# Attention maxima of the first half in fp32, GpSimd splits and a tiled projection in a four-layer kernel

## The chip, the cores and the metric

The kernel runs on one core of one Trainium2 chip. The metric is the device time of one execution in microseconds (us), median of three runs.

## The reference

The input is `x` (4 images, 32 channels, 32x32 pixels). Four layers follow one another. Each is a residual step on a group-normalised input (one group per channel):

- layer 0: a 3x3 convolution with linear and quadratic features,
- layer 1: a 3x3 convolution with padded edges,
- layer 2: one step of a convolutional attention cell, the long part,
- layer 3: a Hartley transform, a product per frequency, and the transform back.

What matters here is layer 2:

```python
xin = jnp.einsum('nchw,oc->nohw', x, W_in) + b_in[None, :, None, None]
...
q = _conv(query, Wq[idx], 'SAME').reshape(n, HEADS, HC, -1)
k = _conv(token, Wk[idx], 'VALID').reshape(n, HEADS, HC, -1)
v = _conv(token, Wv[idx], 'VALID').reshape(n, HEADS, HC, -1)
w = jax.nn.softmax(jnp.einsum('nhcq,nhcd->nhqd', q, k), axis=-1)
a = jnp.einsum('nhcd,nhqd->nhcq', v, w).reshape(n, CA, hh, ww)
```

There are 4 images with 4 heads of 8 channels, 1024 queries and 900 keys each. The other three query/token pairs of the cell use a zero state and reduce to constants (gate biases). A projection to gates, tanh and a 1x1 convolution end the layer.

## The kernel before

**Layout.** Partition 32b+c holds channel c of image b. Everything up to the attention runs once, for all images.

**Before the attention.** TensorE (PE) does layer 0 as 432 matmuls on 32x32 tiles (line 998), sums partial results (1011), and, after the second normalisation on VectorE (DVE), copies shifted images (1026) and does layer 1 (1034). While it waits for a normalisation it multiplies zeros, to keep its clock up: `keep_clock` (line 960) with 128 rows in bfloat16, `keep_clock_rows` (969) on four tiles of 9 rows and 128 columns in fp32, `keep_clock_columns` (975) on four tiles of 128 rows and 32 columns.

**Projection and convolutions.** `W_in` is applied by 24 matmuls (line 1048), one per image half n and row shift r, with all 128 rows and 32 columns of the array. ScalarE (ACT, line 607) and DVE (747) copy the results into `xst` by turns. Then PE does the convolutions for keys (two halves), queries (two halves) and values (two halves) with `conv` (1060), and between them the small products that make the gate biases: `win` (1072, after the window sums of DVE at 755 and 759), `a2` (1078: 36 products with one column) and `gb` (1085).

**Splits and the way through memory.** Scores need fp32 accuracy from bfloat16 matmuls. Keys and queries are therefore written as sums of three bfloat16 parts (high, middle, low): ACT makes parts at 612 to 625, DVE the remainders at 764 to 793. A third key range, "diff", holds second-half keys minus first-half keys. SyncE (SP) writes the parts to memory (479, 482) and reads them back stacked, nine products on 72 rows (`kst`, `qst`; 490, 498).

**Attention.** Work is cut into 8 halves s (image b = s mod 4, half e of the queries). For every half the exact row maximum comes first: 16 rows `a` (4 heads by 4 tiles of 128 queries), each with two blocks of 450 keys (`max_block`, line 1110). In halves 0 and 1, and in 6 of 16 rows after that, a row is a pair: ACT takes relu of the "diff" block (646), and one DVE instruction adds it to the "first" block and takes the maximum (841). Else DVE reduces both blocks (846). `split` (818 to 825) and `turn` (1116, 855) write the negated maxima as three rows, and GpSimd (POOL) sends them into `qst` (576). Then 29 score tiles per half (1133) go through exp on ACT (638) and into the product with the values (1151, last keys 1156).

**Order.** `attention_plan` writes the order of PE, ACT, DVE and POOL by hand. All 32 blocks of half 0, its turn and `FIRST_AHEAD` = 18 further blocks come first, in a ring of six PSUM banks. After that each step of 4 scores takes `BLOCKS_PER_STEP` = 4.15 blocks of later halves, in a ring of three banks, and the values of the step before. The blocks come to an end before the eighth half.

## Time and profile before

| what | us |
|---|---|
| median of 3 runs | 339.88 (339.66 to 342.13) |
| the profiled execution | 339.74 |
| its span, first to last instruction | 337.9 |
| PE busy | 311.3 (92%) |
| DVE busy | 208.7 (62%) |
| ACT busy | 178.0 (53%) |
| POOL busy | 33.4 (10%) |
| PE in the chain that ended last | 79% |

The time of an execution holds the span and what lies around it. Stretches are given in us from the start of the span. PEclk is the clock that TensorE was granted: 1.00 is 2.4 GHz and 0.50 is 1.2 GHz. In the records one fp32 matmul stands as two, and a matmul's duration includes the time in which others run beside it.

### The profile page before, as it was taken

How to read it: one execution, taken by the hardware profiler on the slowest of the kernel's cores; microseconds unless marked ns; L12 is line 12 of the kernel's file. 1: busy time of each engine (PE TensorE's matmuls, PEld its weight loads, DVE VectorE, ACT ScalarE, POOL GpSimd, SP SyncE). 2: the span in 40 equal slices, each digit the busy share in tenths (PEclk: the TensorE clock that was granted, in tenths of full speed). 3: DMA queues.
4: the chain of work that ended last, by engine and by line, in shares of the span. 5: the costliest groups of instructions: out<-in, count | busy, mean ns of one | idle time of the engine just before them, and what ended most of it. 6: DMA issues, size and time to landing. Idle time of an engine off the chain costs nothing.

```text
span 337.9 us, 7025 instructions
## 1 busy us (share of the span) xinstructions
PE 311.3 (92%) x2827; PEld 120.5 (36%) x2827; DVE 208.7 (62%) x472; ACT 178.0 (53%) x337; POOL 33.4 (10%) x35
## 2 busy tenths in 40 slices
PE   5999989999988999999999999999999899977793
PEld 1689523234322223323323223322232222423751
DVE  4970362577288337686868878867787221477364
ACT  1100101135185768787887969888788788300400
POOL 6910400000000000100101001010010100000000
PEclk9999978999896569999999999999999999997798
DMA  7000000005650854750000000000000000000001
GB/s 257 31 4 4 2 0 0 3 0 151 161 121 18 157 132 113 278 250 3 2 3 0 3 2 2 0 2 4 2 0 2 2 3 0 0 2 1 4 2 62
DMA packets 3756, 15.05 MB, mean 45 GB/s; under 512 B 804, under 2 KB 1572, under 8 KB 3308
## 3 DMA queue, kind: packets, MB, share of 16 engines
q1 hardware_dynamic: 3468, 14.50, 14.7%
q8 instruction: 22, 0.36, 0.4%
q0 software_dynamic: 256, 0.11, 0.2%
q14 instruction: 10, 0.08, 0.1%
HBM read 12.13 MB, written 2.37 MB: 43 GB/s over the span
## 4 chain that ended last, share of the span: by engine, by line
PE 79%; DVE 12%; issue 4%; ACT 3%; DMA 1%; ACTq 0%; DVEq 0%
PE ps L1151 16%; PE ps L1133 16%; PE ps L1110 15%; PE ps L998 9%; PE ps L1060 3%; PE ps L1254 3%; PE ps L960 2%; PE ps L1048 2%; ACT arena_b L638 2%; PE ps L1156 2%; PE ps L1209 2%; PE ps L1034 2%; PE ps L1026 1%; PE ps L969 1%; DVE arena_a L921 1%
## 5 line engine op out<-in xcount | busy, mean ns | idle before, releaser
L638 ACT ACTIVATE arena_b<-ps 128x512 f32<-128x512 f32 x232 | 125.4, 605 | 32.3 <-PE ps L1133 31.3
L1110 PE MATMUL ps<-arena_a 72*128 72x450 bf16 x256 | 89.3, 378 | 1.4 <-DVE vrest L811 0.8
L1133 PE MATMUL ps<-arena_a 75*128 75x512 bf16 x224 | 86.7, 397 | 0.7 <-ACT arena_b L638 0.3
L846 DVE TENSOR_REDUCE mx<-ps 128x1 f32<-128x450 f32 x120 | 69.3, 618 | 6.8 <-PE ps L1110 5.8
L841 DVE CUSTOM_DVE_ANT_0 sums<-ps,relus 128x450 bf16<-128x450 f32 x68 | 41.3, 626 | 35.7 <-PE ps L1110 29.7
L1151 PE MATMUL ps<-arena_b,vt 128*32 128x512 f32 x448 | 61.4, 621 | 0.7 <-ACT arena_b L638 0.7
L1133 PEld LDWEIGHTS ps<-arena_a 75*128 75x128 bf16 x224 | 21.9, 99 | 72.5 <-ACT arena_b L638 43.9
L646 ACT ACTIVATE relus<-ps 128x450 f32<-128x450 f32 x68 | 37.3, 552 | 7.0 <-PE ps L1110 7.0
L1110 PEld LDWEIGHTS ps<-arena_a 72*128 72x128 bf16 x256 | 24.2, 101 | 36.9 <-DVE mx L841 9.4
L960 PE MATMUL ps<-zeros 128*128 128x512 bf16 x76 | 21.2, 425 | 4.4 <-DMA xa<-x 3.9
L998 PE MATMUL ps<-arena_b,arena_a 32*32 32x512 f32 x720 | 24.6, 610 | 0.0
L998 PEld LDWEIGHTS ps<-arena_b,arena_a 32*32 32x32 f32 x720 | 21.2, 103 | 2.6
L1060 PE MATMUL ps<-arena_b,cst 128*32 128x450 f32 (+1 forms) x144 | 17.5, 616 | 0.0
L597 ACT ACTIVATE arena_b<-ps 128x512 f32<-128x512 f32 x2 | 1.1, 595 | 28.2 <-PE ps L998 28.2
L576 POOL DMA_DIRECT2D arena_a<-mt_sb x8 | 5.2, 646 | 105.0 <-DVE mt_sb L855 105.0
L1151 PEld LDWEIGHTS ps<-arena_b,vt 128*32 128x32 f32 x448 | 8.9, 109 | 18.5 <-ACT arena_b L638 13.4
L704 DVE SCALAR_TENSOR_TENSOR arena_b<-xp 128x1122 f32<-128x1122 f32 (+2 forms) x12 | 14.8, 1316 | 0.0
L960 PEld LDWEIGHTS ps<-zeros 128*128 128x128 bf16 x76 | 7.5, 106 | 17.0 <-issue 10.9
L665 ACT ACTIVATE arena_a<-arena_a,cst 128x1024 f32<-128x1024 f32 x4 | 4.3, 1138 | 17.1 <-DVE arena_a L921 17.1
L583 POOL TENSOR_TENSOR on<-ot,rden 128x512 f32<-128x512 f32 x7 | 7.3, 1038 | 58.7 <-DVE rden L865 58.7
L863 DVE STREAM_TRANSPOSE ot<-ps 128x512 f32<-128x512 f32 x8 | 5.7, 712 | 11.0 <-PE ps L1156 11.0
L1254 PE MATMUL ps<-arena_b,arena_a 128*64 128x64 f32 x256 | 9.2, 245 | 3.5 <-ACT arena_a L665 3.5
(135 smaller groups left out, 240.8 us busy)
## 6 DMA issues: line engine op xcount, KB each, us to landing
arena_b<-wmodes SPq DMA_DIRECT2D x1, 4096.0 KB, 13.3
arena_a<-k_scratch SPq DMA_DIRECT2D x9, 258.4 KB
arena_a<-q_scratch SPq DMA_DIRECT2D x12, 96.0 KB
arena_a<-q_scratch SPq DMA_DIRECT2D x3, 384.0 KB
k_scratch<-arena_b SPq DMA_DIRECT2D x3, 344.5 KB, 3.3
cst<-consts SPq DMA_DIRECT2D x1, 967.5 KB, 7.8
arena_a<-k_scratch SPq DMA_DIRECT2D x6, 129.2 KB
q_scratch<-arena_b SPq DMA_DIRECT2D x6, 128.0 KB, 4.8
```

Of the source, the lines that this page charges most:

```text
L638: nc.scalar.activation(probs[:, n % PRING, :], ps[:, SCORE_RING[n % len(SCORE_RING)], :], ACT.Exp).then_inc(expd, 1)
L646: nc.scalar.activation(relus[:, d % 3, :], ps[:, block_bank(i), 0:KHALF], ACT.Relu).then_inc(max_relu, 1)
L704: nc.vector.scalar_tensor_tensor(maps[:, 1 + m, 0:n], xp[:, 0:n], VOLTERRA_SCALE, xp[:, at:at + n], ALU.mult, ALU.mult).then_inc(map_ready, 1)
L841: nc.vector.tensor_tensor_reduce(out=sums[:, d % 2, :], in0=bank, in1=relus[:, d % 3, :], scale=1.0, scalar=-3.0e38, op0=ALU.add, op1=ALU.max,
L846: nc.vector.tensor_reduce(mx[:, a, e:e + 1], bank, AX.X, ALU.max).then_inc(max_read, 1)
L960: mm(ps[:, bank, :], zeros[:, 0:P], zeros[:, 0:512], start=True, stop=True)
L998: last = mm(ps[column, b, :].rearrange("p (y x) -> p y x", x=W // 2), l0w[row, 2 * r + i, :], window(image, py, px + 16 * e, 0, H, W // 2) ...
L1060: last = mm(ps[32 * b:32 * b + 32, bank + e, 0:ny * cols].rearrange("p (y x) -> p y x", x=cols), weights[:, px, :], window(xst[:, b, :], f ...
L1110: mm(ps[:, block_bank(i), 0:KHALF], qst[0:PAIR_ROWS, e, g, qt * P:(qt + 1) * P], kst[0:PAIR_ROWS, g, at:at + KHALF], start=True, stop=True ...
L1133: last = mm(ps[:, bank, :], kst[0:S_ROWS, g, t * P:(t + 1) * P], qst[0:S_ROWS, e, g, :], start=True, stop=True)
L1151: last = mm(ps[32 * h:32 * h + 32, bank, :], vt[:, t, half % B * HEADS + h, :], probs[:, (n0 + h) % PRING, :], start=(t == 0), stop=False, ...
L1254: last = mm(banks(4 * k2, 4)[64 * jh:64 * jh + 64, 64 * l:64 * l + 64], xv[:, k2, l, jh], wv[:, k2, l, jh], start=True, stop=True)
```

## The change

- **Half 0's maxima in fp32.** Image 0's keys and first query half are kept in fp32 (`kc`, `qc`). Three matmuls with a constant 32x128 matrix (`spread`) put the 8 channels of head h on rows 32h to 32h+7 (`kf`, `qf`). The 32 blocks of half 0 then are fp32 matmuls on 32-row tiles (`first_block`), on five banks. They come in four groups of 8, and between the groups PE does the values' convolution, `a2` and `gb`; the second query half, the values' transposes and half 1's first blocks follow.
- **Low parts on GpSimd.** ACT makes only the high parts. POOL makes the middle and low parts (`low_parts`), three instructions per range. DVE's and ACT's instructions for them go.
- **Projection.** 24 matmuls on 32x32 tiles, in an order in which the four images and three row shifts of a half follow one another.
- **Zeros.** `keep_clock` alone, 11 times and 8 times, in place of the row and column forms.
- **Plan.** `FIRST_AHEAD` 6, `BLOCKS_PER_STEP` 4.4; the key transfers of image 0 in one set.

```diff
-FIRST_AHEAD = 18
-WIDE_AHEAD = 12
-BLOCKS_PER_STEP = 4.15
+FIRST_RING = (0, 1, 2, 3, 4)
+FIRST_AHEAD = 6
+BLOCKS_PER_STEP = 4.4
...
-    for s in range(2 * B):
+    for qt in range(HALF_TILES):
+        for h in range(0, HEADS, 2):
+            for kind in ("diff", "first"):
+                for a in (h * HALF_TILES + qt, (h + 1) * HALF_TILES + qt):
+                    stream.append(("max", i, 0, a, kind))
+                    i += 1
+    stream.append(("split", 0))
...
+    for s in range(1, 2 * B):
...
+    group = 2 * ROWS_OF_MAX // HALF_TILES
+    plan.append(("v", 0, 0))
+    take(group)
+    plan.append(("v", 0, 1))
+    take(group)
+    plan += [("v", 0, 2), ("a2",)]
+    take(group)
+    plan += [("v", 1, 0), ("gb",)]
+    take(group)
+    plan += [("v", 1, 1), ("v", 1, 2), ("vs",)]
+    take(1)
+    plan += [("q1",), ("vt",)]
+    take(FIRST_AHEAD)
...
+            high = (k_high, len(K_RANGES)), (q_high, 1)
+            rest = ((k_split, 3 * len(K_RANGES) - 1), (q_split, 2)), ((k_split, 3 * len(K_RANGES)), (q_split, 3))
+            for s, (k_wait, q_wait) in enumerate((high, *rest)):
+                sp.wait_ge(*k_wait)
                 sp.dma_start(k_dram[:, s].rearrange("c g n -> g c n"), k_parts[:, s, :]).then_inc(kd_written, 16)
-            for s in range(PARTS):
-                sp.wait_ge(q_part[s], 1)
...
-            stack_k(0, 0, HEADS // 2)
+            stack_k(0, 0, HEADS)
             sp.wait_ge(qd_written[0], PARTS * 16)
             stack_q(0, 0, 0, HEADS)
-            stack_k(1, HEADS // 2, HEADS)
-            stack_k(2, HEADS, 2 * HEADS)
+            stack_k(1, HEADS, 2 * HEADS)
             stack_q(1, 0, HEADS, 2 * HEADS)
...
+            def low_parts(whole, res, parts, split, n):
+                nc.gpsimd.tensor_tensor(res, whole, parts(0), ALU.subtract).then_inc(split, 1)
+                pool.wait_ge(split, n + 1)
+                nc.gpsimd.tensor_copy(parts(1), res).then_inc(split, 1)
+                pool.wait_ge(split, n + 2)
+                nc.gpsimd.tensor_tensor(parts(2), res, parts(1), ALU.subtract).then_inc(split, 1)
+            for i, cols in enumerate(K_RANGES):
+                pool.wait_ge(k_high, i + 1)
+                low_parts(kc[:, cols], k_res[:, cols], lambda s: k_parts[:, s, cols], k_split, 3 * i)
...
+            pool.wait_ge(spread_done, 3)
+            low_query(0)
             for item in plan:
-                if item[0] == "turn":
...
+                if item[0] == "vt":
+                    pool.wait_ge(vt_ready, 2 + HEADS)
...
+                    pool.wait_ge(vt_zeroed, 3 + HEADS)
+                    low_query(1)
+                elif item[0] == "turn":
...
+            act.wait_ge(k_done, 1)
+            nc.scalar.activation(kc[:, 0:KHALF], ps[:, 2, 0:KHALF], ACT.Copy).then_inc(kc_act, 1)
+            nc.scalar.activation(k_parts[:, 0, 0:KHALF], ps[:, 2, 0:KHALF], ACT.Copy).then_inc(k_high, 1)
+            act.wait_ge(kc_zeroed, 1)
+            for i in (1, 2):
+                act.wait_ge(kc_dve, i)
+                nc.scalar.activation(k_parts[:, 0, K_RANGES[i]], kc[:, K_RANGES[i]], ACT.Copy).then_inc(k_high, 1)
...
+                nc.scalar.activation(qc[:, half], ps[:, bank, :], ACT.Copy).then_inc(qc_act, 1)
+                nc.scalar.activation(q_parts[:, 0, half], ps[:, bank, :], ACT.Copy).then_inc(q_high, 1)
+            high_query(0, 4)
+            act.wait_ge(spread_done, 1)
+            nc.scalar.activation(kf[:, 0:KHALF], ps[:, 0, 0:KHALF], ACT.Copy).then_inc(first_act, 1)
+            act.wait_ge(spread_done, 3)
+            nc.scalar.activation(qf, ps[:, 2, :], ACT.Copy).then_inc(first_act, 1)
...
+            nc.vector.tensor_scalar(xb[:], xc[:], c_("bout"), None, ALU.add).then_inc(xb_ready, 1)
...
-            keep_clock_rows(3)
+            keep_clock(6, 11)
...
-            keep_clock_columns(6, 1)
-            keep_clock_rows(1)
-            keep_clock_columns(6, 1)
+            keep_clock(6, 8)
...
-            for n in range(2 * B):
-                e, b = divmod(n, B)
+            win = c_("win")
+            for e in range(2):
                 for r in range(3):
-                    last = mm(ps[32 * r:32 * r + 32, (2 + n) % 8, :].rearrange("p (y x) -> p y x", x=W),
-                              c_("win")[:, 32 * b:32 * b + 32],
-                              window(xp, r, 1, 16 * e, 16, W), start=True, stop=True)
-                last.then_inc(xin_done, 1)
...
+                    for b in range(B):
+                        row = slice(32 * b, 32 * b + 32)
+                        n = e * B + b
+                        last = mm(ps[32 * r:32 * r + 32, (2 + n) % 8, :].rearrange("p (y x) -> p y x", x=W),
+                                  win[row, 32 * b:32 * b + 32], window(xp[row], r, 1, 16 * e, 16, W),
+                                  start=True, stop=True)
+                        if r == 2:
+                            last.then_inc(xin_done, 1)
...
-                for e in range(2):
...
+            for e in range(2):
+                pe.wait_ge(xin_act, 2 * (e + 1))
+                pe.wait_ge(xin_dve, 2 * (e + 1))
+                for px in range(3):
+                    last = conv(2 + e, qkv[:, 1], KH, KH, 1, e, px)
+                last.then_inc(k_done, 1)
...
+            pe.wait_ge(xin_ready, 1)
+            for px in range(3):
+                last = conv(4, qkv[:, 0], H, W, 0, 0, px)
+            last.then_inc(q_done, 1)
+            pe.wait_ge(kc_act, 1)
+            mm(ps[:, 0, 0:KHALF], c_("spread", 0, 32), kc[0:32, 0:KHALF], start=True, stop=True).then_inc(spread_done, 1)
+            pe.wait_ge(kc_dve, 2)
+            mm(ps[:, 1, 0:KHALF], c_("spread", 0, 32), kc[0:32, KDIFF:KW], start=True, stop=True).then_inc(spread_done, 1)
+            pe.wait_ge(qc_act, 1)
+            pe.wait_ge(k_high, 1)
+            mm(ps[:, 2, :], c_("spread", 0, 32), qc[0:32, 0:HALF], start=True, stop=True).then_inc(spread_done, 1)
...
+                h, qt = divmod(a, HALF_TILES)
+                row = slice(32 * h, 32 * h + 32)
+                at = {"first": 0, "diff": KHALF}[kind]
+                mm(ps[:, block_bank(i), 0:KHALF], qf[row, qt * P:(qt + 1) * P], kf[row, at:at + KHALF],
+                   start=True, stop=True).then_inc(max_scored, 1)
...
+                if n == 0:
+                    pe.wait_ge(k_in[0], PARTS * 16)
+                    pe.wait_ge(q_in[0], PARTS * 16)
...
-            pe.wait_ge(q_part[2], 2)
-            keep_clock(2, 3)
-            pe.wait_ge(k_in[0], PARTS * 16)
-            pe.wait_ge(q_in[0], PARTS * 16)
-            pe.wait_ge(vt_ready, 2 + HEADS)
...
+                if item[0] == "v":
+                    _, e, px = item
+                    if e == 1 and px == 0:
+                        pe.wait_ge(xin_ready, 2)
...
+                        pe.wait_ge(q_high, 1)
+                        pe.wait_ge(first_act, 2)
+                        pe.wait_ge(first_dve, 1)
+                    first_block(item[1], item[3], item[4])
```

The first place is PE's program from layer 1's end to the first score. Before it reads as follows (line 1048 projection, 1060 convolutions, 1110 blocks of maxima, 1133 scores; `arena_a` holds keys and queries).

```order
L960 MATMUL ps<-zeros 128x512 x7
L969 MATMUL ps<-zeros 128x512 x12
L1026 MATMUL ps<-xp,cst 32x386 x9
...
L1060 MATMUL ps<-arena_b,cst 32x512 x24
L1078 MATMUL ps<-win,cst 32x1 x36
L1060 MATMUL ps<-arena_b,cst 32x450 x24
L1085 MATMUL ps<-a,cst 32x1 x12
L1091 MATMUL ps<-cst,arena_b 128x128 x7
L1096 MATMUL ps<-cst,arena_b 4x128 x4
L960 MATMUL ps<-zeros 128x512 x3
L1110 MATMUL ps<-arena_a 128x450 x36
L1116 MATMUL ps<-ident_b,mparts 48x128
```

After, the same stretch (998 zeros, 1082 convolutions, 1104 to 1109 the spreading matmuls, 1147 the fp32 blocks of half 0, 1116 `a2`, 1124 `gb`, 1167 the turn, 1161 blocks of half 1).

```order
L998 MATMUL ps<-zeros 128x512 x18
L1049 MATMUL ps<-xp,cst 32x386 x9
...
L1109 MATMUL ps<-arena_b,cst 128x512
L1082 MATMUL ps<-arena_b,cst 32x450 x4
L1147 MATMUL ps<-arena_a 128x450 x8
...
L1116 MATMUL ps<-win,cst 32x1 x36
L1147 MATMUL ps<-arena_a 128x450 x8
L1082 MATMUL ps<-arena_b,cst 32x450 x4
L1124 MATMUL ps<-a,cst 32x1 x12
L1147 MATMUL ps<-arena_a 128x450 x8
L1082 MATMUL ps<-arena_b,cst 32x450 x8
L1167 MATMUL ps<-ident_b,mparts 48x128
L1082 MATMUL ps<-arena_b,cst 32x512 x12
```

The blocks of half 0 moved ahead of five sixths of the values' convolution, `a2`, `gb`, half of the queries' convolution and the transposes.

The second place is POOL's program after the last memset of `xst` (585 to 589); before, nothing stood between that memset and the ones of `vt` (615, 618). [...]

```order
L589 MEMSET arena_b 32x4x34
L594 ISA
L594 TENSOR_TENSOR arena_b<-arena_b 128x450
L596 CAST arena_b<-arena_b 128x450
L598 TENSOR_TENSOR arena_b<-arena_b 128x450
...
L598 TENSOR_TENSOR arena_b<-arena_b 128x512
L626 DMA arena_a<-mt_sb 3x16x128
L615 MEMSET vt 128x112
L618 MEMSET vrest 4x4 x4
L594 TENSOR_TENSOR arena_b<-arena_b 128x512
```

Twelve instructions of splitting stand ahead of the first transfer of maxima, and three more ahead of the second.

## Rows read from the trace of the kernel before

**Rows 1.** Busy us per engine by stretch (start:end, length), then PEclk, DMA share, GB/s.
```profile
46.40:53.00 6.60, 6.60 (x29) 1.54 (x22) 1.86 (x7) 1.47 (x3) 0.00 (x0) 0.50 0.00 0
83.70:87.00 3.30, 3.30 (x20) 0.86 (x16) 0.69 (x1) 0.35 (x1) 0.00 (x0) 0.50 0.66 202
93.50:101.00 7.50, 7.16 (x29) 1.90 (x29) 6.37 (x23) 7.04 (x14) 0.61 (x5) 1.00 0.60 128
101.00:104.50 3.50, 2.33 (x9) 0.49 (x7) 3.33 (x16) 2.56 (x5) 0.00 (x0) 0.95 0.00 0
104.50:124.30 19.80, 19.43 (x56) 5.35 (x57) 8.91 (x30) 12.81 (x25) 0.76 (x1) 0.50 0.57 116
139.20:246.40 107.20, 107.20 (x610) 33.19 (x609) 84.29 (x200) 88.68 (x176) 8.36 (x10) 1.00 0.09 37
```

**Rows 2.** Chain of waits, 40 to 64 us: start, duration, what.
```profile
44.23 3.70 PE ps L969 x24
47.93 4.01 PE ps L1026 x18
51.94 1.26 PE ps L960 x3
53.20 5.17 PE ps L1034 x12
```

**Rows 3.** Chain of waits, 62.8 to 93.6 us.
```profile
62.88 6.66 PE ps L1048 x45
...
74.79 0.57 DVE win L759 x3
...
75.79 5.29 PE ps L1060 x48
81.08 2.06 PE ps L1078 x72
...
89.57 0.56 PE ps L1085 x24
...
91.44 0.69 DVE vt L803
...
93.52 0.35 PE ps L1110
```

**Rows 4.** Chain of waits, whole span, the longest pieces.
```profile
8.93 28.95 PE ps L998 x674
...
139.21 0.86 PE ps L1156 x2
```

**Rows 5.** Groups by line and form, 62 to 110 us: busy us, mean ns, idle before.
```profile
L841 DVE CUSTOM_DVE_ANT_0 sums<-ps,relus 128x450 bf16<-128x450 f32 x23 | 13.1, 624 | 2.1 <-PE ps L1110 1.6 <-issue 0.2
L646 ACT ACTIVATE relus<-ps 128x450 f32<-128x450 f32 x24 | 12.9, 546 | 6.8 <-PE ps L1110 6.7
...
L755 DVE TENSOR_REDUCE wsum<-xp 128x32 f32<-128x960 f32 x3 | 3.2, 1129 | 0.0
L747 DVE TENSOR_SCALAR arena_b<-ps,cst 96x512 f32<-96x512 f32 x4 | 3.0, 747 | 5.0 <-PE ps L1048 5.0
```

**Rows 6.** Timeline of PE, 59 to 63 us: start, duration, engine, line, what.
```profile
60.27 1.14 PE L969 MATMUL ps<-zeros 9*128 9x512 f32 x8
```

**Rows 7.** Timeline of SP's queue, 68 to 94 us.
```profile
84.59 2.27 SPq L490 DMA_DIRECT2D arena_a<-k_scratch  x3
```

**Rows 8.** Line 583 on POOL: ns min/median/max, first and last start.
```profile
L583 POOL TENSOR_TENSOR on<-ot,rden x7: 1037/1037/1042, 142.1 to 269.5; 128x512 f32<-128x512 f32 x7
L583 POOLq MODIFY_POOL_CONFIG  x2: 37/37/37, 130.4 to 130.4; - x2
```

**Rows 9.** Timeline of PE, 110 to 128 us.
```profile
110.62 0.63 PE L1133 MATMUL ps<-arena_a 75*128 75x512 bf16 x1
...
127.16 0.38 PE L1133 MATMUL ps<-arena_a 75*128 75x512 bf16 x1
...
127.57 0.38 PE L1133 MATMUL ps<-arena_a 75*128 75x512 bf16 x1
```

More of the change, by code:

```diff
@@ L151, in attention_plan @@
         i += 1
-    for at in [at for at, item in enumerate(stream) if item[0] == "turn"]:
+    for at in [at for at, item in enumerate(stream) if item[0] == "turn" and item[2] > 0]:
         n = min(MOVED, len(stream) - 1 - at)
@@ L359, in build @@
         k_padded = sem("k_padded")
[L360 to L361 removed]
+        q_in = [sem(f"q_in{i}") for i in range(B + 1)]
+        k_in = [sem(f"k_in{b}") for b in range(B)]
+        max_ready = sem("max_ready")
         max_scored = sem("max_scored")
@@ L1053, in conv @@
-            def conv(bank, weights, rows, cols, first, signal):
-                ny = rows // 2
-                for e in range(2):
-                    pe.wait_ge(xin_ready, e + 1)
-                    for px in range(3):
-                        for b in range(B):
-                            last = mm(ps[32 * b:32 * b + 32, bank + e, 0:ny * cols].rearrange("p (y x) -> p y x", x=cols),
-                                      weights[:, px, :],
-                                      window(xst[:, b, :], first, first + px, ny * e, ny, cols),
-                                      start=(px == 0), stop=(px == 2))
-                    last.then_inc(signal, 1)
+                    for b in range(B):
[6 more added lines that the diff above has]
+                            last.then_inc(xin_done, 1)
@@ L1066, in _, with conv @@
+            def conv(bank, weights, rows, cols, first, e, px):
+                ny = rows // 2
+                for b in range(B):
+                    last = mm(ps[32 * b:32 * b + 32, bank, 0:ny * cols].rearrange("p (y x) -> p y x", x=cols),
+                              weights[:, px, :], window(xst[:, b, :], first, first + px, ny * e, ny, cols),
+                              start=(px == 0), stop=(px == 2))
+                return last
             qkv = c_("qkv").rearrange("p (a s o) -> p a s o", a=3, o=32)
@@ L1095, in _ @@
-            for h in range(HEADS):
-                last = mm(ps[32 * h:32 * h + KREST, 1, 3 * P:4 * P], vs[:, DT * P:KEYS], c_("ident"),
-                          start=True, stop=True)
-            last.then_inc(vt_done, 1)
+            for e in range(2):
[4 more added lines that the diff above has]
+                last.then_inc(k_done, 1)
@@ new lines, in gate_biases, with turn_values @@
+            def gate_biases():
+                pe.wait_ge(a2_ready, 1)
+                proj2 = c_("proj2").rearrange("p (s o) -> p s o", o=32)
+                for r in images:
+                    for i in range(3):
+                        last = mm(ps[r, 5, 8 + i:9 + i], proj2[r, i, :], a2[r, :], start=True, stop=True)
+                last.then_inc(gb_done, 1)
+            def turn_values():
+                pe.wait_ge(vs_ready, 1)
+                for t in range(DT):
+                    last = nc.tensor.transpose(ps[:, 6 + t // 4, (t % 4) * P:(t % 4 + 1) * P],
+                                               vs[:, t * P:(t + 1) * P], c_("ident"))
+                    if t == 3:
+                        last.then_inc(vt_done, 1)
+                for h in range(HEADS):
+                    last = mm(ps[32 * h:32 * h + KREST, 7, 3 * P:4 * P], vs[:, DT * P:KEYS], c_("ident"),
+                              start=True, stop=True)
+                last.then_inc(vt_done, 1)
@@ L1101, in max_block @@
             def max_block(i, s, a, kind):
                 before = block_before(i, block_bank(i))
-                if before is not None:
+                if before is None:
+                    pe.wait_ge(q_high, 2)
+                else:
                     pe.wait_ge(*blocks_read[before])
@@ L1353, in layout_consts @@
     put("ident", np.eye(P, dtype=np.float32))
+    spread = np.zeros((HEADS, HC, HEADS, 32), np.float32)
+    for h in range(HEADS):
+        spread[h, :, h, 0:HC] = np.eye(HC, dtype=np.float32)
+    put("spread", spread, 32)
     m = transform_matrix(MODES)
```

308 lines of the change are left out of this document (141 added, 167 removed).

## Prediction

> **What bounds the kernel now.** I read the busy times first: PE is busy 92% of the span and makes 79% of the chain that ended last, so PE's own program is the thing to count. Then I cut the span into stages and read clock, engines and transfers in each [rows 1]; then the chain of waits before the attention [rows 2 to 4]; last the groups and timelines that price single instructions [rows 5 to 9].
>
> The reader should see three regimes in rows 1. From 139.2 to 246.4, five halves, PE has no idle time (107.2 of 107.2), ACT is busy 83% and DVE 79%: a half costs 21.4 us, and PE sets it. From 93.5 to 104.5 half 0's maxima run alone, at DVE's pace. And TensorE runs at 1.2 GHz in three stretches: 46.4 to 53, 83.7 to 87, and 104.5 to 124.3. Before the first it multiplied zeros on 9 rows [rows 2], before the second it did the products with one column at 81.08 [rows 3], before the third it had thin blocks and then about 1.2 us of nothing (2.33 busy of 3.5). The third lies partly under ACT, but it stretches the first half: from the first score at 110.62 [rows 9] to the end of half 0's values at 139.21 [rows 4] are 28.6 us.
>
> In the chain the blocks of half 0 do not wait for memory when they begin: up to 93.52 the chain is projection, convolutions and the small products on PE, and then DVE's copies of the values from 91.44 on [rows 3]. So taking away the trip through memory frees nothing by itself. What can be gained is that half 0's maxima, 9.9 us on DVE with PE 30% idle, share their time with the convolutions.
>
> **Zeros before layer 1.** Twelve fp32 products of 9 rows go, eleven dense ones come. Three dense zeros took 1.26 at 1.2 GHz [rows 2], 0.42 each, so 0.21 at 2.4 GHz: 2.3 us for eleven, which still end before the normalised input that layer 1's copies wait for until 47.9. If the clock stays up, those copies take 2.0 in place of 4.0 us and the three zeros after them 0.6 in place of 1.3: **-2.7**. If it falls as before, 0. A loss by a low clock during the eleven is possible: 4.7 us would end 1.0 later. I take -2.7: the clock fell behind the 9-row form, and rose again after the dense zeros at 51.9. Two small DVE instructions (identity, fill of the maxima) move ahead of layer 1's weights; the image copies on PE cover them.
>
> **Projection and keys.** Before: 24 matmuls in 6.66 us, three tiles beside one another [rows 3]. Twelve tiles of 32x32 can run together. Layer 0 does 432 such matmuls in 28.95 us [rows 4], 67 ns each, so 24 take 1.6 and end 0.85 later (one fp32 pass of 512 columns: 5.17 / 6 [rows 2]). But ACT and DVE must read eight banks, 0.75 us each on DVE [rows 5]; the first half is ready 3.3 us after the start, the second at 4.8. The keys' convolution costs 2.65 x 450/512 = 2.3 per half [rows 3], so it ends 3.3 + 2 x 2.3 + 0.1 = 8.0 after the start. Before, it ended before the sums at 74.79, about 74.6, 11.7 after the start: **-3.7**. In after-times: start 60.2, keys 68.2.
>
> **From the keys to the first fp32 block.** DVE's window sums follow its last copy at 65.0: 3 x 1.13 [rows 5] and 0.6, to 69.0. PE stands 0.8 for them; 0.4 for their product; half of the queries' convolution 2.65, to 72.0. Three spreading matmuls stand alone in the array: 0.86 x 450/512 = 0.76, twice, and 0.86, to 74.4. The copies to `kf` and `qf` cost 0.55 to 0.62 each [rows 5]; the one after the last spread cannot hide: 75.2.
>
> **Half 0's maxima.** A block of 450 columns takes 0.76 on its own rows; four row tiles do run side by side (eight records in 1.14 us [rows 6]). But five banks and the order diff, diff, first, first let only two to three run: d0 and d1 to 0.76; f0, f1, d2 to 1.5; d3 waits for ACT's 0.55 on d0 (1.6 to 2.35); f2 follows d1's relu (2.15 to 2.9); f3 follows DVE's 0.62 on f0 (2.4 to 3.15). So **3.15** per group, 12.6 for four, where DVE alone would need 16 x 0.62 = 9.9. Between them stand four of the six chunks of the values' convolution (each 0.76; the first is done by 75.2, so three count), `a2` with 2.1, `gb` with 0.6 [rows 3]: 75.2 + 12.6 + 2.3 + 2.7 = 92.8. Two more chunks, 94.3, hide most of the split (1.0); turn 95.1; second half of the queries 97.7; transposes 99.1; DVE's copies 2.1 (91.44 to 93.5 [rows 3]), to 100.7. Half 1's six blocks need DVE after that: first score at **102**, 8.6 before 110.62: 2.7 and 3.7 from the terms above, and only 2.2 from the new order.
>
> **Transfers.** The stacked copies begin at 84.59 [rows 7] and moved until about 101 (DMA share 0.00 after it [rows 1]), 16.4 us. POOL's parts decide when they begin now. One two-input POOL instruction of 512 elements is 1.04 us [rows 8], so 0.92 for 450; the cast is not in the trace: between 0.4 and 1.0 by that row, taken 0.55. A range costs 2.4 to 2.9 with waits. Starts at 67.4, 71.2 and 74.0; keys done 76.8, first queries 80.0; SP's stacking from about 80.8; half 1's data at 97.2. Its blocks ask for them at 99.3. So POOL is covered by 2 us; past that each microsecond counts fully.
>
> [...]
>
> **Half 0 and the rest.** Only 6 blocks of half 1 are ahead, where there were 18: 13 relus in place of 7 fall beside the exps. An ACT instruction costs 0.50 (88.68 / 176 [rows 1]) to 0.55 [rows 5]; at 0.54 a step of 4 exps and 2.2 relus is 3.35 us, against 2.8 on PE (21.4 for 7.6 steps), for six steps. First values 1.5 steps after the first score, at 5.0; the fifth at 5.0 + 4 x 3.35 = 18.4; three more at PE's pace and the short step of the last keys, 7.9: 26.3. **-2.3** against 28.6 if the clock stays up. The stream now holds 225 blocks behind the first score at 33.4 per half, before 213 at 31.5: both 6.7 halves, so the end keeps its shape. The 10 more blocks after half 0 cost 0.2 each (score and block together 0.41 [rows 9]): **+2.0**.
>
> **Sum.** The profiled execution is 339.74, its span 337.9: 1.8 around it, and 0.1 under the median. With a clock that never falls: -8.6 - 2.3 + 2.0 = -8.9, 330.9. Two places threaten it. In the groups `a2` fills 2.1 us as it did before the fall at 83.7; at 1.2 GHz a group is 5.35 (the same order with 1.5 per block: d3 2.35 to 3.85, f3 3.85 to 5.35), a chunk 1.5. Two groups and three chunks, 4.4 + 2.3: first score 108.6, **+6.6**, if the clock rises again under the second half of the queries. And in the first steps, with no values yet, PE has about 1.7 us of work in 3.35; if the clock falls there, the values of two or three steps cost double: **+3.3**, half of the 6.9 that the low clock from 110.5 to 124.3 can at most have cost.
>
> **The cases.**
>
> - *The clock is lost once* (0.43): 334.2 or 337.5; I take **335**, for the first steps are the thinner place.
> - *Never lost* (0.22): 331. For it: dense work between the groups. Against it: three losses before.
> - *Lost twice* (334.2 + 6.6), *or POOL late by 8 to 10* (0.23): 340. For it: `a2` and thin steps both remain.
> - *Slower* (0.12), one mechanism: the three lone spreading matmuls use a quarter of the rows, with waits between; if the clock falls there, by 75, and does not rise before the second half of the queries, all of them and the four groups run at 1.2 GHz: spreads +2.4, groups 4 x 2.2, five chunks +3.8, part of the queries +1.5: first score 118.5, and 347.4. It decides if PEclk is 0.50 from 75 on.
> - That the change does not do what it says: PE would not run 32-row tiles side by side. Rows 6 exclude it for 9 rows, and the order shows the blocks ahead of the convolutions; I give it nothing of its own.
>
> One per cent, 3.4 us, is about what a measurement of this kernel can tell. Faster than 336.5 are all of the second case, 0.65 of the first and a little of the third: 0.52. Slower than 343.3: the last and a trace of the third, 0.13. The rest is 0.35. The range leaves out the fast end of the second case and the slow case: 329 to 343.
>
> **What would show it.** PEclk at 46 to 50 is 1.00 and layer 1 starts near 50.5. Projection to keys takes 8 us. First fp32 block near 75, groups 3.2 us apart without what lies between. First score at 100 to 108. ACT without idle time in half 0, 26 to 30 us long. Steady halves 21.8. The forecast is wrong if the score waits for half 1's data (POOL the cause), if a group takes over 4 us at 2.4 GHz, or if the steady halves change by more than 0.6.

## The result: slower, and the profile after

The changed kernel took 351.56 us in the median (lowest 350.29), the kernel before 339.81: a ratio of 1.032, 95% interval 1.025 to 1.039. The forecast was 335.0, range 329 to 343. Single executions of one kernel can be several us longer at a lower mean clock (one of the four of the changed kernel took 374.08, and two of four in e5 and six of ten in e7 below are longer by 5 to 11 us); medians here hold them and the ratios leave most of them out, so where they differ I go by the ratios and the profiled executions.

The profiled execution took 350.29 with a span of 348.2, against 339.74 and 337.9: 10.3 us are to be found. The page of the changed kernel, 40 slices of 8.7 us for the first two rows (the last row gives busy us, mean ns of one, then the idle time before them and what ended it):

```profile
PE   5999787999998998998989999999997999886693
...
PEclk9999999999558799999999999999998589999898
...
PE 64%; DVE 16%; issue 12%; ACT 3%; DMA 3%; POOL 1%; ACTq 0%; DVEq 0%; POOLq 0%
...
L1187 PE MATMUL ps<-arena_a 75*128 75x512 bf16 x224 | 86.8, 401 | 4.8 <-DMA arena_a<-mt_sb 4.3
```

The same of the kernel before, slices of 8.4 us:

```profile
PEclk9999978999896569999999999999999999997798
...
L1133 PE MATMUL ps<-arena_a 75*128 75x512 bf16 x224 | 86.7, 397 | 0.7 <-ACT arena_b L638 0.3
```

PE has left the chain in part: 64% where it had 79%, DVE now 16%. The score matmuls (line 1187, before 1133) wait 4.3 us for a DMA, which they did not before: that of the negated maxima, `mt_sb`, which POOL sends into `qst` at the end of every half's maxima. And PEclk has two dents that differ from before: a deeper one before the attention and a new one late in it.

**Where the 10.3 us are.** The last product of a half (line 1210, before 1156) marks its end. Timeline of PE, changed kernel, those rows alone (start, duration):

```profile
136.51 1.02 PE L1210 MATMUL ps<-arena_b,vrest 128*128 128x512 f32 x2
...
160.12 1.02 PE L1210 MATMUL ps<-arena_b,vrest 128*128 128x512 f32 x2
...
251.34 1.02 PE L1210 MATMUL ps<-arena_b,vrest 128*128 128x512 f32 x2
...
277.59 1.92 PE L1210 MATMUL ps<-arena_b,vrest 128*128 128x512 f32 x2
...
298.92 1.12 PE L1210 MATMUL ps<-arena_b,vrest 128*128 128x512 f32 x2
```

The same of the kernel before:

```profile
139.05 1.02 PE L1156 MATMUL ps<-arena_b,vrest 128*128 128x512 f32 x2
...
160.53 1.02 PE L1156 MATMUL ps<-arena_b,vrest 128*128 128x512 f32 x2
...
246.23 1.02 PE L1156 MATMUL ps<-arena_b,vrest 128*128 128x512 f32 x2
...
267.31 1.02 PE L1156 MATMUL ps<-arena_b,vrest 128*128 128x512 f32 x2
...
287.50 1.12 PE L1156 MATMUL ps<-arena_b,vrest 128*128 128x512 f32 x2
```

The first score is at 109.10 (before 110.62 [rows 9]), so -1.5. Half 0 lasts 27.4 from there instead of 28.4: -1.0. Halves 1 to 5 take 114.8 instead of 107.2: +7.6. Half 6 takes 26.25 instead of 21.08: +5.2; half 7 21.33 instead of 20.19: +1.1. What follows is 1.1 shorter (49.3 against 50.4); over all the runs below it is 48.5 to 50.4, whichever the kernel, so I do not put this term down to the change. The sum is +10.3. The whole loss lies in halves 1 to 7: 162.4 us where there were 148.45.

**What happens at a boundary.** Chain of waits of the changed kernel, 128 to 138 us, where half 1's maxima end:

```profile
129.27 0.63 DVE sums L869
...
130.79 0.06 DVE mparts L852
...
131.57 1.07 DVE mx L874 x2
132.65 0.13 DVE mt_sb L893
132.78 0.29 issue
133.07 2.15 DMA arena_a<-mt_sb
135.22 0.05 issue
135.27 0.39 PE ps L1187
```

Half 1's last row maximum ends at 129.90; then come the split on DVE, the turn on PE, and, behind two readings of moved blocks (1.07 us), the copy; then POOL's DMA. From the last maximum to the first score of half 1 are 5.4 us, and PE has run out of half 0's work: its timeline shows this score with 1.21 us of idle time before it.

**The late dent.** Timeline of PE, changed kernel, 262 to 282 us:

```profile
265.12 0.38 PE L1187 MATMUL ps<-arena_a 75*128 75x512 bf16 x1
267.41 0.27 PE L1167 MATMUL ps<-ident_b,mparts 128*48 128x128 bf16 x1 [1.91 <-DVE mparts L852]
267.61 1.94 PE L1205 MATMUL ps<-arena_b,vt 128*32 128x512 f32 x8
269.48 1.91 PE L1187 MATMUL ps<-arena_a 75*128 75x512 bf16 x4
```

At the last split PE stands 1.91 us, and from then on a set of values takes 1.94 instead of 1.06. The windows give PEclk 0.50 from 268 to 280. That is half 6's +5.2.

**The early dent.** Windows of the changed kernel around the fp32 groups (columns as in [rows 1]: length, then busy us and instructions of PE, PE's weight loads, DVE, ACT and POOL, then PEclk, DMA share and GB/s):

```profile
82.00:85.30 3.30, 3.30 (x84) 2.27 (x83) 1.15 (x4) 0.07 (x1) 0.00 (x0) 1.00 0.77 164
85.30:90.00 4.70, 4.70 (x17) 2.16 (x16) 1.97 (x7) 2.08 (x4) 0.00 (x0) 0.59 0.86 150
90.00:95.00 5.00, 5.00 (x41) 2.19 (x42) 1.01 (x5) 0.38 (x1) 0.00 (x0) 0.50 0.48 111
95.00:99.40 4.40, 4.40 (x18) 1.67 (x18) 2.47 (x9) 1.70 (x4) 0.00 (x0) 0.50 0.11 34
```

The same PE timeline gives the groups (line 1147) and the value sums `a2` (line 1116):

```profile
78.82 3.52 PE L1147 MATMUL ps<-arena_a 32*128 32x450 f32 x16
...
83.18 2.13 PE L1116 MATMUL ps<-win,cst 32*32 32x1 f32 x72
85.24 5.08 PE L1147 MATMUL ps<-arena_a 32*128 32x450 f32 x16
...
92.72 5.95 PE L1147 MATMUL ps<-arena_a 32*128 32x450 f32 x16
```

The clock fell behind `a2`, as it had in the kernel before [rows 1, 3], and two groups took 5.1 and 5.95 instead of 3.5.

### The profile page after: what moved, and what is told of

It reads as the page before. It is cut to its first block, busy times and chain, and to the rows that moved or that the text cites. A ratio compares the mean times of both kernels' runs of the same rounds, so it can differ in the third digit from the quotient of the medians.

```text
span 348.2 us, 7042 instructions
## 1 busy us (share of the span) xinstructions
PE 315.3 (91%) x2833; PEld 123.5 (35%) x2833; DVE 204.5 (59%) x466; ACT 176.2 (51%) x338; POOL 46.7 (13%) x49
## 4 chain that ended last, share of the span: by engine, by line
PE 64%; DVE 16%; issue 12%; ACT 3%; DMA 3%; POOL 1%; ACTq 0%; DVEq 0%; POOLq 0%
PE ps L1205 11%; PE ps L1187 11%; PE ps L1021 8%; PE ps L1161 8%; PE ps L1147 5%; PE ps L1082 4%; PE ps L1319 3%; DMA arena_a<-mt_sb 3%; PE ps L998 2%; PE ps L1210 2%; ACT arena_b L688 2%; DVE mx L874 2%; DVE sums L869 2%; PE ps L1274 2%; PE ps L1057 1%
## 5 line engine op out<-in xcount | busy, mean ns | idle before, releaser
L1161 PE MATMUL ps<-arena_a 72*128 72x450 bf16 x224 | 77.0, 362 | 2.5 <-DVE mx L869 1.7
L1205 PE MATMUL ps<-arena_b,vt 128*32 128x512 f32 x448 | 63.1, 637 | 0.5 <-ACT arena_b L688 0.4
L1161 PEld LDWEIGHTS ps<-arena_a 72*128 72x128 bf16 x224 | 21.8, 99 | 34.4 <-DVE mx L874 9.1
L998 PE MATMUL ps<-zeros 128*128 128x512 bf16 x92 | 23.8, 405 | 5.9 <-DMA xa<-x 3.7
L1082 PE MATMUL ps<-arena_b,cst 128*32 128x450 f32 (+1 forms) x144 | 18.9, 653 | 0.7 <-DVE arena_b L804 0.7
L1147 PE MATMUL ps<-arena_a 32*128 32x450 f32 x64 | 18.3, 747 | 0.0
L998 PEld LDWEIGHTS ps<-zeros 128*128 128x128 bf16 x92 | 8.8, 103 | 19.6 <-issue 8.8
L647 ACT ACTIVATE arena_b<-ps 128x512 f32<-128x512 f32 x2 | 1.1, 595 | 27.8 <-PE ps L1021 27.8
L1205 PEld LDWEIGHTS ps<-arena_b,vt 128*32 128x32 f32 x448 | 9.0, 110 | 17.0 <-ACT arena_b L688 10.3
```

The lines of the kernel that those rows point to most:

```text
L998: mm(ps[:, bank, :], zeros[:, 0:P], zeros[:], start=True, stop=True)
L1082: last = mm(ps[32 * b:32 * b + 32, bank, 0:ny * cols].rearrange("p (y x) -> p y x", x=cols), weights[:, px, :], window(xst[:, b, :], first ...
L1147: mm(ps[:, block_bank(i), 0:KHALF], qf[row, qt * P:(qt + 1) * P], kf[row, at:at + KHALF], start=True, stop=True).then_inc(max_scored, 1)
L1161: mm(ps[:, block_bank(i), 0:KHALF], qst[0:PAIR_ROWS, e, g, qt * P:(qt + 1) * P], kst[0:PAIR_ROWS, g, at:at + KHALF], start=True, stop=True ...
L1205: last = mm(ps[32 * h:32 * h + 32, bank, :], vt[:, t, half % B * HEADS + h, :], probs[:, (n0 + h) % PRING, :], start=(t == 0), stop=False, ...
```

## The experiments

My theory after this: the stream of maxima runs too close ahead. Six blocks of lead, of which the turn, moved behind four blocks of the next half, leaves two, do not cover the 5.4 us of split, turn and DMA; each boundary is late, and a late boundary can drop the clock. The rivals: the early dent is the loss; 4.4 blocks a step cost by themselves; the fp32 blocks or GpSimd's parts do it.

One table serves all: times in us from the traces (the end of a half is the start of its last product), the last column the ratio to the kernel before of the same chip session, with its interval.

| run | first score | end of half 0 | halves 1 to 7 | span | ratio (95%) |
|---|---|---|---|---|---|
| before | 110.6 | 139.05 | 148.45 | 337.9 | 1 |
| changed | 109.1 | 136.51 | 162.41 | 348.2 | 1.032 (1.025 to 1.039) |
| e1_lead14 | 113.9 | 140.36 | 153.24 | 342.7 | 1.021 (1.015 to 1.028) |
| e2_dense | 110.0 | 138.77 | 165.78 | 353.1 | 1.055 (1.046 to 1.064) |
| e3_before_lead6 | 107.0 | 139.59 | 162.60 | 350.7 | 1.037 (1.026 to 1.047) |
| e4_zeros_projection | 103.4 | 131.41 | 151.29 | 333.1 | 0.985 (0.978 to 0.992) |
| e5_keep_clock | 106.0 | 133.74 | 163.56 | 346.5 | 1.021 (1.010 to 1.033) |
| e6_plan18 | 115.8 | 141.91 | 148.45 | 338.9 | 1.005 (1.001 to 1.008) |
| e7_plan18_keep | 110.8 | 136.94 | 148.45 | 333.9 | 0.992 (0.985 to 0.999) |
| e8_best | 102.9 | 126.11 | 148.45 | 325.0 | 0.962 (0.954 to 0.970) |
| e9_zeros_only | 106.4 | 134.51 | 151.31 | 334.4 | 0.989 (0.984 to 0.994) |
| e10_lead14_rate415 | 113.1 | 141.32 | 157.37 | 347.9 | 1.032 (1.021 to 1.043) |
| e11_clock_kept | 110.5 | 133.69 | 148.46 | 332.5 | 0.983 (0.976 to 0.990) |
| e12_gpsimd_longer | 115.3 | 141.07 | 148.45 | 339.8 | 1.006 (1.003 to 1.009) |

### The plan's numbers

**e1_lead14**, the changed kernel with more lead:

```diff
-FIRST_AHEAD = 6
+FIRST_AHEAD = 14
```

> The changed kernel with 14 blocks of maxima instead of 6 ahead of the first score; still 4.4 blocks a step. Lead theory (the maxima run too close ahead, so that each half's split, turn and DMA of the maxima end after the half before it): the wait of the scores for that DMA (4.3 us in the changed kernel, 6 times) falls under 1 us, a half goes from about 22.7 back to about 21.4 us (7 of them: -8 to -9), and the stretch at 0.50 from 267 to 281 us goes (about -5); the 8 blocks more ahead of the first score cost about +3. Together about 340, between 338 and 343. Clock rival (the loss is the stretch at 0.50 from 86 to 104 us, behind the value sums): nothing changes there, 350 to 354. Steady-work rival (4.4 instead of 4.15 blocks a step make TensorE the bound): 4.4 stays, 352 to 354.

345.56. The page's group of the scores no longer waits for `mt_sb`:

```profile
L1187 PE MATMUL ps<-arena_a 75*128 75x512 bf16 x224 | 84.7, 391 | 1.2 <-ACT arena_b L688 0.8
```

The late dent is gone too, as the lead theory says, and eight blocks more cost 4.8 before the first score (I had 3). But halves 1 to 5 still take 22.5 on the average, not 21.4, and PE reads busy for 111.4 of their 112.4 us, so there is no wait in sight. So there is a second cost, which I had given to a rival.

**e2_dense**, the changed kernel with more blocks a step:

```diff
-BLOCKS_PER_STEP = 4.4
+BLOCKS_PER_STEP = 5.0
```

> The changed kernel with 5.0 instead of 4.4 blocks of maxima a step and still 6 ahead. Lead theory: the lead grows by about 4.5 blocks a half, so that the wait for the DMA of the maxima stays at the first one or two boundaries and goes from the third on; the middle halves get about 0.9 us longer each for their denser blocks and the last two shorter; about 343, between 340 and 347. Steady-work rival: more blocks a step make it slower, 353 to 358. Clock rival: 349 to 352.

356.24: the lead theory's number was wrong by 13 and the rival's right. Halves 1 to 3 take 24.8 on the average, 3.34 more than at 4.15, for 7.6 x 0.85 = 6.5 blocks more: 0.52 us each. In e1 it was (112.4 - 107.2) / 5 = 1.04 a half for 1.9 blocks: 0.55 each. Two rates, one price, and far from the 0.2 that a block takes on PE. Groups of two halves in the kernel before (182 to 224.5 us), weight loads of blocks:

```profile
L1110 PEld LDWEIGHTS ps<-arena_a 72*128 72x128 bf16 x61 | 5.8, 97 | 6.5 <-DVE mx L846 1.8 <-issue 0.8 <-ACT relus L646 0.3
```

and of two halves of e1 (185.5 to 230.5 us):

```profile
L1161 PEld LDWEIGHTS ps<-arena_a 72*128 72x128 bf16 x65 | 6.2, 97 | 10.3 <-DVE mx L874 3.2 <-ACT relus L696 1.9 <-DVE mx L869 1.2
```

In e2's halves 2 and 3 (50.1 us) it is 15.6 for 74 loads. The loads stand longer for the readers of their bank, DVE and ACT, while PE's matmuls read as busy. So PE's busy share does not tell these kernels apart: two halves take 45.0 us in e1 and 42.5 in the kernel before, and PE reads 99 and 100% busy (96% in e2's halves 2 and 3). My reading is that, with three banks and 0.62 us a reading, a block that comes sooner than its bank is free holds up the scores behind it. A longer ring was not tried, so this is argued and not shown; but the readers themselves are not full: DVE is busy 77% and ACT 79% of e1's 45.0 us, and 78% and 75% of e2's halves 1 to 3 (79% and 82% of the 42.5 us before).

**e3_before_lead6**, the kernel before with the changed kernel's numbers:

```diff
-FIRST_AHEAD = 18
-WIDE_AHEAD = 12
-BLOCKS_PER_STEP = 4.15
+FIRST_AHEAD = 6
+WIDE_AHEAD = 6
+BLOCKS_PER_STEP = 4.4
```

> The kernel before with only the plan's numbers of the changed one: 6 blocks ahead (the ring of six banks ends with them) and 4.4 a step; attention parts, low parts, projection as before. Lead theory: the first score comes about 4 us earlier, but the boundaries of the halves get the wait for the DMA of the maxima (0.8 us once in the kernel before, now several times 1 to 2 us) and perhaps the stretch at 0.50 late in the attention: 342 to 349, so slower than before by 2 to 9. Rivals (fp32 blocks, GpSimd parts, or the clock behind the value sums are the cause): no loss without them, 335 to 340.

352.51 in the profiled run, with none of the fp32 blocks, GpSimd parts or dense zeros. Its halves 1 to 7 take 162.60, as the changed kernel's 162.41. The page's group of the scores:

```profile
L1133 PE MATMUL ps<-arena_a 75*128 75x512 bf16 x224 | 88.6, 407 | 10.3 <-DMA arena_a<-mt_sb 9.5
```

It lost more than 9 because half 0's boundary cost one wait of 4.46 us and the clock behind it (PEclk 0.50 from 137.2 to 142). The plan alone makes the loss; the rivals that lie in the first half fall.

**e6_plan18**, the changed kernel with the numbers of the kernel before:

```diff
-FIRST_AHEAD = 6
-BLOCKS_PER_STEP = 4.4
+FIRST_AHEAD = 18
+BLOCKS_PER_STEP = 4.15
```

> The changed kernel with the plan's numbers of the kernel before, 18 blocks ahead and 4.15 a step. From 14 ahead and 4.4 a step (first score at 113.9, halves of 22.5 us) and its 0.6 us for each block more ahead of the first score: first score at 116, then the halves of the kernel before (about 21.4 us): 341 to 344. So the plan gives back 7 to 9 of the 10.5 us, and what is left above the kernel before is the late first score. If blocks a step do not matter: 346 to 348.

341.25, as expected: halves 1 to 7 are 148.45, to the hundredth those of the kernel before. So of the 10 us that were lost the two numbers are 9, and the rest of the change is about +1.5. The 9 are a trade: the halves give back 14.0, half 0 1.3 and the end 0.7, and the twelve blocks more ahead of it make the first score 6.7 later.

**e10_lead14_rate415**, e1 with one number changed:

```diff
-BLOCKS_PER_STEP = 4.4
+BLOCKS_PER_STEP = 4.15
```

> The changed kernel with 14 blocks ahead and 4.15 a step, one number away from the run with 14 and 4.4 (345.6). If the rate costs by itself (each block more in a half 0.5 us, although TensorE shows no idle time): the middle halves fall from 22.5 to 21.4 us and the time to 340 to 343; the lead shrinks by 1.5 blocks a half, so the last boundaries show the wait for the DMA of the maxima again. If only the lead matters: 345 to 347, since it is smaller at each boundary than there.

349.85, a miss by 7. The rate part held: halves 1 to 3 take 21.56, 21.29 and 21.63, so the rate costs by itself. But the lead ran out faster than I allowed for: halves 4 to 6 take 22.4, 23.5 and 25.7. A wait of 1.75 us between halves 5 and 6, up to 250.45, left PEclk at 1.00; at the last split PE stood 2.40 us, and behind it the clock went (windows, 270 to 280 us):

```profile
270.00:275.00 5.00, 3.98 (x18) 0.73 (x22) 0.85 (x5) 1.16 (x2) 0.64 (x1) 0.53 0.03 4
275.00:280.00 5.00, 5.00 (x16) 1.41 (x8) 0.68 (x1) 1.83 (x4) 0.00 (x0) 0.50 0.00 0
```

Lead and rate are one budget. 4.15 a step is 31.5 blocks a half where the stream holds 33, so 1.5 of lead go per half: 18 last just to the end, 14 do not, and 6 need 4.4, which costs by itself.

### The clock in the first half

**e5_keep_clock**, the changed kernel with dense zeros among the value sums:

```diff
                 for s in range(9):
                     last = mm(ps[r, 5, 0:1], v2w[r, s, :], win9[r, 1, s:s + 1], start=(s == 0), stop=(s == 8))
+                keep_clock(7, 2)
```

> The changed kernel with two dense zero matmuls behind each image's nine value sums (8 in all, some 1.7 us at 2.4 GHz), plan as in the changed kernel. If the thin value sums are what lets the clock fall at 86 us: the groups and the other fp32 work from 85 to 105 us run at 1.00 instead of 0.50, their 16.9 us become about 10.5, and the first score comes at 104 to 105 instead of 109.1; 345 to 347 in all. Lead theory: the boundaries of the halves keep their waits, so it stays well above the kernel before (339 to 340). Clock rival (this stretch is the whole loss): 339 to 341. If other gaps drop the clock anyway: 350 to 352.

348.50 in the profiled run (median of four 352.86). PEclk is 1.00 up to 130, so in this kernel the zeros among the thin sums keep it up. That thin sums drop the clock wherever they stand does not follow: e9, e4 and e8 below run the same 36 products with no zeros among them, and PEclk stays at 1.00 behind them. The first score comes 3.1 earlier, not 4 to 5, because the sums with their zeros take 4.8 us of PE where the sums alone took 2.1; 1.7 of it is left in the span. Timeline of PE, its first boundary:

```profile
131.86 0.39 PE L1188 MATMUL ps<-arena_a 75*128 75x512 bf16 x1 [2.97 <-DMA arena_a<-mt_sb]
...
133.74 1.91 PE L1211 MATMUL ps<-arena_b,vrest 128*128 128x512 f32 x2
```

PE, with PEclk at 1.00 from the first score to 130, is through with it sooner than half 1's maxima come: it waits 2.97 us where the changed kernel waited 1.21, and the clock goes there instead (1.91 for the last product, PEclk 0.50 from 133.0 to 135.5). What is gained ahead of a wait is in part given back at it, and half 1 is 1.1 longer.

**e7_plan18_keep**, both edits, of e5 and e6:

> Both edits: 18 ahead, 4.15 a step, and the dense zero matmuls at the value sums. If the two losses are separate they add: first score at about 111 to 112, halves of 21.4: 336 to 340, level with the kernel before. If one covers the other: 341 to 344.

336.0 in the profiled run (median of ten 341.22), ratio 0.992. With the plan mended the zeros are worth 5.0 at the first score and at the end of the profiled executions.

**e9_zeros_only** and **e4_zeros_projection**, parts of the change put into the kernel before, with the zeros' edit and the projection's as the diff of the change has them:

> The kernel before with the dense zero matmuls in place of the thin ones, and nothing else of the change. The prediction put -2.7 on them and -3.7 on the projection; together they gave -5.7 (333.2 against 339.0). If the terms were sized right, 336 to 338 here, with the clock at 1.00 from 40 to 55 us. If the zeros gave nothing and the projection all: 339 to 340.

> The kernel before with two parts of the change alone: the dense zero matmuls in place of the thin ones, and the projection on 32x32 tiles. As costed in the prediction: -2.7 for the clock between 44 and 53 us and -3.7 for the projection, together 333 to 335. Rival (a later stretch at 0.50 takes it back, or the chain of the splits of the keys hides it): 337 to 340.

Zeros alone: ratio 0.989, first score at 106.4, 4.3 earlier. Of that 3.0 are there at the start of the projection (59.91 against 62.88), and 1.7 come in the values' convolution behind `a2`, where the clock now stays up. With the projection: 333.24, ratio 0.985; the keys' convolution ends 3.8 earlier and the first score comes at 103.4, another 3.0 earlier. Windows of e9, where [rows 1] had 0.50:

```profile
48.00:53.00 5.00, 5.00 (x25) 2.10 (x20) 0.15 (x1) 1.47 (x3) 0.00 (x0) 1.00 0.00 0
```

Timeline of PE, e9, the values' convolution behind `a2` (`a2` has no zeros among its products there and ends at 80.17):

```profile
80.11 4.84 PE L1058 MATMUL ps<-arena_b,cst 128*32 128x450 f32 x48
```

and the same in the kernel before:

```profile
83.07 6.50 PE L1060 MATMUL ps<-arena_b,cst 128*32 128x450 f32 x48
```

Both lose 2.9 of this again in halves 6 and 7: behind the last split PEclk falls to 0.50 for some 7 us. Timeline of PE, e9, the turn of the last split:

```profile
258.15 0.22 PE L1114 MATMUL ps<-ident_b,mparts 128*48 128x128 bf16 x1 [1.31 <-DVE mparts L825]
```

The kernel before stands there as long and keeps its clock (PEclk 1.00 from 258 to 275):

```profile
262.68 0.22 PE L1116 MATMUL ps<-ident_b,mparts 128*48 128x128 bf16 x1 [1.30 <-DVE mparts L825]
```

**e8_best**, e4 with zeros in the stretch that DVE paces:

```diff
                     max_block(*item[1:])
+                    if item[4] == "first" and item[1] < 2 * ROWS_OF_MAX + FIRST_AHEAD:
+                        keep_clock(6, 1)
...
-            keep_clock(2, 3)
+            keep_clock(6, 6)
```

> The kernel before with the dense zeros and the projection on 32x32 tiles (333.2 in the run above), and one dense zero matmul behind every second block of maxima until the first score, six ahead of the first block: it keeps the clock where it fell from about 90 to 116 us. The blocks themselves go at the rate of VectorE's readings (29 in 10.1 us) and gain little; the 13 scores, 13 blocks and 16 values from 103.4 to 116.2 take about half of their 12.8 us if ScalarE (busy 0.93 there) lets them: 328 to 331. If ScalarE is the bound of that half: 332 to 334.

327.13, the fastest of all, 3.8% below the kernel before. Its page and windows:

```profile
PEclk9999999999999999999999999999999999996798
```

```profile
105.00:110.00 5.00, 4.83 (x27) 1.53 (x30) 2.07 (x8) 5.00 (x12) 0.00 (x0) 1.00 0.74 143
```

The clock stays up to the end of the attention, with PEclk 1.00 from 102.9 to 274.6. ACT has no idle time from the first score to 115 us, so it, and not PE, sets the first steps of half 0, which takes 23.2 us from its first score (28.4 before). The zeros cost nothing: the first score is at 102.9, before them 103.4.

### The fp32 first half and GpSimd

**e11_clock_kept**, e7 with zeros up to the first score:

```diff
                     turn_values()
+                    keep_clock(0, 2)
...
                     max_block(*item[1:])
+                    if kind == "first" and i < 2 * ROWS_OF_MAX + 1 + FIRST_AHEAD:
+                        keep_clock(0, 1)
```

> The run with 18 ahead, 4.15 a step and dense zeros at the value sums (336.0 undisturbed), with two more dense zeros behind the turning of the values and one behind every second block until the first score, so that the clock stays up there as in the fastest kernel so far (327.1). What is left between the two is then the fp32 first half itself with its order of convolutions and the GpSimd parts. With the first score at 110 against 102.9: 331 to 334, so still 4 to 7 slower than 327.1. If its loss was only clock: 326 to 329.

334.48, 7.4 above e8; the first score is 7.6 later, and the halves after half 0 are equal. With clock and plan equal, the new first half is a loss. Not all 7.6 are the fp32 blocks: `a2` with its zeros takes 4.77 here, from 83.11 to 87.88, and 2.06 in e8, where it has none and PEclk stays at 1.00. That is 2.7; whether e11 could have done without these zeros was not tried. About 4.9 are left for the rest of the new first half. PE timeline of e11:

```profile
74.19 3.73 PE L1148 MATMUL ps<-arena_a 32*128 32x450 f32 x16
...
92.79 3.52 PE L1148 MATMUL ps<-arena_a 32*128 32x450 f32 x16
...
102.87 0.55 PE L1162 MATMUL ps<-arena_a 72*128 72x450 bf16 x2
```

From 74.2 to 102.9 PE has next to no idle time, and only then come the blocks of half 1, at DVE's pace. In e8 the bfloat16 blocks begin at 86.1, when the transfers land:

```profile
86.07 0.54 PE L1112 MATMUL ps<-arena_a 72*128 72x450 bf16 x2 [0.91 <-DMA arena_a<-q_scratch]
```

All 50 are through by 102.9, since PE had done the convolutions while it waited. The trip through memory was covered but for these 0.91 us and 1.5 us of zeros ahead of them; the fp32 blocks took its place with 14.3 us of PE time.

**e12_gpsimd_longer**, e6 with each first subtraction of the keys done three times:

```diff
                 pool.wait_ge(k_high, i + 1)
+                for again in range(2):
+                    nc.gpsimd.tensor_tensor(k_res[:, cols], kc[:, cols], k_parts[:, 0, cols], ALU.subtract
+                                            ).then_inc(again_done, 1)
+                    pool.wait_ge(again_done, 2 * i + again + 1)
```

> The run with 18 ahead and 4.15 a step (341.25), with the first subtraction of each part of the keys done three times on GpSimd instead of once: six subtractions of about 1.05 us more, 6.4 us in which nothing else of GpSimd's chain runs. If GpSimd's low parts are hidden, as the prediction costed them, behind TensorE's work: their transfers, which end at about 96 us there, end at about 102, still ahead of the first block of image 1 at 107.3, and the time stays within 340 to 343. If GpSimd or the transfers behind it were on the path: 345 to 349.

341.19 against 341.25. Windows of e12, the end of the transfers (DMA share):

```profile
100.00:102.00 2.00, 2.00 (x16) 0.39 (x8) 0.94 (x7) 0.00 (x0) 0.00 (x0) 0.50 0.39 127
102.00:104.00 2.00, 2.00 (x17) 0.56 (x17) 0.22 (x1) 0.92 (x1) 0.67 (x1) 0.79 0.00 0
```

They end at 102 instead of 96, ahead of half 1's first block at 106.7, and the time does not move. GpSimd's parts are hidden here by 6 us and more.

## Why the prediction was wrong

**Right.** The zeros: the clock stayed at 1.00 and in e9 they gave 3.0 at the start of the projection (I had 2.7); the 1.7 that followed behind `a2` I had not foreseen. The projection: start to keys 7.8 us in the changed kernel (8.0), and 3.8 at the end of the keys between e9 and e4 (3.7), of which 3.0 reach the first score. The first fp32 block at 74.25 (75.2). `a2` as a place where the clock goes: with that loss the working gave a first score at 108.6, and it came at 109.1. GpSimd covered: e12.

**Sizes off, one against the other.** A group took 3.5 to 3.7 at PEclk 1.00, not 3.15. (Where I wrote 2.4 and 1.2 GHz, the traces show a rate: a score and a block, 512 and 450 columns, begin 0.41 us before the next pair at PEclk 1.00, in the kernel before at 127.16 [rows 9; PEclk from 126.5 to 129], and 0.80 at 0.50, in e3 at 137.99, so 2.35 and 1.20 columns per ns.) Half 0 in the changed kernel was 27.4 long, within the 26 to 30 named. Both places I called threatened lost the clock: 0.50 behind `a2`, and 0.62 and 0.61 in the first steps, from 109.1 to 118. For that case the sum had -2.0 at the first score and +1.0 for half 0; it measured -1.5 and -1.0. The +3.3 for the first steps is about right where the lead is long: half 0 takes 26.1 in e7, with PEclk 0.50 from 110.8 to 116 and 0.63 to 121, and 23.2 in e11, with 1.00 throughout. With six blocks ahead it does not show: in e5, with PEclk at 1.00 in the first steps, half 0 takes 27.8, of which 2.97 are the wait for half 1's maxima at its end. (Half of 6.9 is 3.45, besides, and not 3.3.)

**The step that failed** is "Half 0 and the rest": "both 6.7 halves, so the end keeps its shape. The 10 more blocks after half 0 cost 0.2 each: **+2.0**". It measured +14.0, and e3 and e6 show that the two numbers of the plan make all of it. Two things were wrong in it. I counted whether the stream is as long as before and not how far ahead it runs: the chain from a half's last maximum to its first score (5.4 us) needs a lead, and six blocks less four do not give it. That is 9.2 of the 14.0 (changed kernel against e1), 6.7 of it in the last two halves, where the clock went behind the last split. And I priced a further block at PE's own 0.2 because PE reads 100% busy in these halves [rows 1]; e1 and e2 give 0.52 to 0.55. That is the other 4.8. The test that I had named ("if the steady halves change by more than 0.6") was the right one.

**The rivals.** None of mine was it: the clock lost twice, at 340, is the first half's part of what happened; the slow case put the clock in the wrong place (the spreads ran at 1.00). POOL late by 8 to 10 us, the other branch of the case at 340, is a term that no run shows. POOL's first two-input instruction in the changed kernel, from its timeline, and the two `MODIFY_POOL_CONFIG` records of the same line, from the view of line 594 (count, ns, first and last start):

```profile
66.46 1.05 POOL L594 TENSOR_TENSOR arena_b<-arena_b 128x450 f32<-128x450 f32 x1 [2.22 <-ACT arena_b L662]
```

```profile
L594 POOLq MODIFY_POOL_CONFIG  x2: 2/2/2, 64.2 to 64.2; - x2
```

ACT's high part, for which it waits, ran from 65.77 for 0.54, to 66.31. The subtraction starts 0.15 later and takes 1.05, the later ones of line 594 1.04 to 1.15. Only 2.3 us lie between those records at 64.2 and the start, 2.22 of them the wait for ACT: a delay by the first use would have to fit in there, and whether there was one the trace does not tell. Past that, e12 makes GpSimd's parts some 6 us later and the time does not move.

**Still open.** Whether a ring of four banks would take the price off a further block; why the clock falls behind `a2` in the kernel before and the changed one but not in e4, e8 and e9, with the same products; and why 1.3 us of waiting at the last split drop it in e4 and e9 but not in the kernel before, e1, e6, e7, e8, e11 or e12, which stand there as long. In e8 the gain of 8.1 us over e4 in the span holds 2.8 from this, which the zeros far ahead of it may have had no part in.

## What to carry to other kernels

Where one stream of work prepares the next stage of another, its lead is a number of its own: time the chain from its last item to the first use, and keep the lead above that to the end, not only the total in balance. Price an extra item in a full stage by running two rates: here PE read 96 to 99% busy while a further block cost 0.5 us and not its own 0.2. Give the clock dense filler where another engine sets the pace (e8: no cost over 50 blocks, 4.8 us back in half 0), and before you replace a trip through memory look at whether the engine that would wait has other work to do meanwhile.
